# A GNN and mixture-of-experts layer on one core: unused slots of the run list name 108 zero rows in turn instead of one

### Which function is being tuned?

```python
# x (12500, 256), src and dst (200000,), edge_weight (200000,); src is the row that a message is added to
def gnn(x, edge_row, edge_col, edge_val, weight, b):
    h = jnp.matmul(x, weight)
    msgs = edge_val[:, None] * h[edge_col]
    return jax.ops.segment_sum(msgs, edge_row, num_segments=12500) + b

def reference(...):
    x = x + gnn(_layernorm(x), src, dst, edge_weight, L0_gnn_weight, L0_gnn_b)
    # ffn: a second layer norm, a router, the top 2 of 8 experts (256 -> 512 -> 256), weighted sum
    x = x + ffn(_layernorm(x)[None], ...)[0]
    return x
```

### What was edited?

`fill` stays zero in the place and weight words, but an iota on GpSimd writes row numbers into the index words: within each 27 runs of the fill the 108 slots name the rows 12545 to 12652, in turn. `FILLW` is 324, so `SPARES` is 324 / 12 x 4 = 108. `h_rows` grows by these 108 rows, which are written with zeros from the tile `empty`. Row 0 and the spare rows are stored under a semaphore of their own, for which GpSimd waits before the first gather, and the fill waits for the iota.

```diff
+SPARES = FILLW // RW * RUN
-    h_rows = nc.dram_tensor("h_rows", (NT * P + 1, D), F32).ap()
+    h_rows = nc.dram_tensor("h_rows", (NT * P + 1 + SPARES, D), F32).ap()
...
-            sp.wait_ge(s_zero, 1)
+            sp.wait_ge(s_spread, 1)
             fill_grid = runs_out.rearrange("(p t) w -> p (t w)", p=P)
             for k in range(FILLS):
                 sp.dma_start(fill_grid[:, k * FILLW:(k + 1) * FILLW], fill).then_inc(s_fill, 16)
-
-            sp.dma_start(h_rows[0:1, :], fill[0:1, 0:D]).then_inc(s_fill, 16)
...
             sp.wait_ge(s_zero, 2)
+            sp.dma_start(h_rows[0:1, :], empty[0:1, 0, 0:D].bitcast(F32)).then_inc(s_spare, 16)
+            sp.dma_start(h_rows[NT * P + 1:NT * P + 1 + SPARES, :], empty[0:SPARES, 0, 0:D].bitcast(F32)).then_inc(s_spare, 16)
...
+            pool.wait_ge(s_zero, 1)
+            g.iota(fill.rearrange("p (r w c) -> p r w c", w=3, c=RUN)[:, :, 0, :], [[RUN, FILLW // RW], [1, RUN]], base=NT * P + 1,
+                   channel_multiplier=0, allow_small_or_imprecise_dtypes=True).then_inc(s_spread, 1)
...
-            pool.wait_ge(s_fill, 16 * (FILLS + 1))
+            pool.wait_ge(s_fill, 16 * FILLS)
...
             for b in range(2):
                 pool.wait_ge(s_hst[b], 16 * PAIRS // 2 * BODIES)
+            pool.wait_ge(s_spare, 32)
```

More of the change, by code:

```diff
@@ L87 @@
 FILLW = NRUN * RW // (P * FILLS)
+assert FILLW % RW == 0
+SPARES = FILLW // RW * RUN
+assert SPARES <= P
 ECAP = (-(-NODES // EROWS) + 1) * EROWS
@@ L413, in gnn_moe @@
         s_cast, s_left = sem("s_cast"), sem("s_left")
+        s_spread, s_spare = sem("s_spread"), sem("s_spare")
         s_fill, s_zero, s_zeroed = sem("s_fill"), sem("s_zero"), sem("s_zeroed")
@@ L1138, in _ @@
             sort_chunks(0)
-            act.wait_ge(s_fill, 16 * (FILLS + 1))
+            act.wait_ge(s_fill, 16 * FILLS)
             load_weights(1)
```

### Where does the old version spend its time?

How to read it: one execution, slowest core, us unless ns; L and a number is a source line. 1 busy time by engine, 2 the same in 40 slices (tenths; PEclk the granted TensorE clock), 3 DMA queues, 4 the chain that set the end, 5 groups by cost and what they waited for, 6 DMA issues and landing times.

```text
span 4172.3 us, 63951 instructions
## 1 busy us (share of the span) xinstructions
PE 3070.3 (74%) x15820; PEld 1977.2 (47%) x15821; DVE 2712.1 (65%) x6680; ACT 895.1 (21%) x1785; POOL 2854.1 (68%) x2581
## 2 busy tenths in 40 slices
PE   4876888848777777787777777767774445999994
PEld 3654566533333333333333333333333445888984
DVE  8898999955555555555555555555547775777773
ACT  2544444410000000000000000000003663444441
POOL 0576887777777777777777777777762775555553
PEclk8988999975666766656676666666655556999997
DMA  1132111103333333333333333333388334555556
GB/s 65 59 115 84 39 38 38 37 25 105 104 105 102 105 104 104 103 105 105 102 106 105 106 106 105 106 106 106 105 81 204 130 107 110 91 91 91 93 92 163
DMA packets 222063, 401.28 MB, mean 96 GB/s; under 512 B 53272, under 2 KB 154445, under 8 KB 219461
## 3 DMA queue, kind: packets, MB, share of 16 engines
q0 software_dynamic: 136320, 282.90, 29.0%
q1 hardware_dynamic: 78020, 100.02, 8.0%
q10 hardware_dynamic: 7552, 16.78, 1.2%
HBM read 303.88 MB, written 108.56 MB: 99 GB/s over the span
## 4 chain that ended last, share of the span: by engine, by line
PE 59%; issue 18%; DVE 10%; POOL 5%; DMA 2%; ACT 2%; DVEq 2%; POOLq 0%; ACTq 0%; SPq 0%
PE psum L912 36%; PE psum L956 11%; PE psum L800 4%; POOL expert_in L702 3%; DVE lohot L1581 2%; PE psum L787 2%; PE psum L822 2%; ACT place L1012 1%; PE psum L782 1%; DMA sums<-rows,node_st 1%; PE psum L788 1%; DVE acc L1590 1%; PE psum L967 1%; POOL runs_out L663 1%; DVEq L462 1%
## 5 line engine op out<-in xcount | busy, mean ns | idle before, releaser
L912 PE MATMUL psum<-rows,lohot 128*128 128x256 f32 x3456 | 1627.6, 594 | 593.0 <-DVE lohot L1581 336.0
L687 POOL DMA_INDIRECT rows<-h_rows,fold x1728 | 1673.7, 969 | 548.3 <-issue 473.3
L912 PEld LDWEIGHTS psum<-rows,lohot 128*128 128x128 f32 x3456 | 797.9, 274 | 1398.9 <-DVE lohot L1581 717.2
L1590 DVE TENSOR_TENSOR acc<-acc,psum 128x256 f32 x1728 | 728.4, 422 | 861.3 <-PE psum L912 850.1
L663 POOL DMA_INDIRECT runs_out<-rec_out,addr x420 | 612.0, 1457 | 302.5 <-issue 296.6
L1581 DVE TENSOR_SCALAR lohot<-ramp,fold 128x128 f32<-128x128 f32 x1728 | 618.0, 364 | 134.8 <-issue 127.6
L726 POOL DMA_INDIRECT sums<-rows,node_st x212 | 334.2, 1576 | 295.4 <-DVE rows L1854 213.2
L1166 ACT CAST fold<-psum 128x32 int32<-128x32 f32 x54 | 10.0, 186 | 2107.3 <-PE psum L895 2069.6
L702 POOL DMA_INDIRECT expert_in<-rows,slot_st x196 | 226.6, 1156 | 125.9 <-issue 63.0
L800 PE MATMUL psum<-lovals,rows 128*128 128x192 bf16 x3136 | 285.6, 247 | 23.1 <-DVE lovals L1512 23.1
L956 PE MATMUL psum<-acc,late 128*128 x2544 | 286.6, 273 | 6.8 <-DVE late L1839 6.8
(11 more groups left out here) (265 smaller groups left out, 2640.1 us busy)
## 6 DMA issues: line engine op xcount, KB each, us to landing
rows<-h_rows,fold POOLq DMA_INDIRECT x1728, 2.8
late<-expert_in SPq DMA_DIRECT2D x106, 260.0 KB, 3.2
sums<-acc SPq DMA_DIRECT2D x7, 1792.0 KB, 15.8
out_dram<-sums SPq DMA_DIRECT2D x4, 3125.0 KB, 27.2
acc<-in_x_dram SPq DMA_DIRECT2D x13, 896.0 KB
h_rows<-late SPq DMA_DIRECT2D x42, 256.0 KB, 2.9
acc<-in_L_ffn_W_dram ACTq DMA_DIRECT2D x16, 512.0 KB, 9.0
weight_pairs<-acc ACTq DMA_DIRECT2D x8, 1024.0 KB
```

The lines of the kernel that those rows point to most:

```text
L687: pool.indirect_dma_start(out=rows[:, slot_k, :], out_offset=None, in_=h_rows[:, :], in_offset=bass.IndirectOffsetOnAxis(ap=rec_idx[:, b, ...
L912: mm(bank[k % 4][:, 0:D], pick[:, k % 4, :], rows[:, k % PER, :], start=True, stop=True).then_inc(s_sum, 1)
L1590: v.tensor_tensor(at, at, bank[k % 4][:, 0:D], ALU.add).then_inc(s_acc, 1)
```

### How long did it take before?

| | |
|---|---|
| time, median of 3 runs | 4171.56 us (4166.47 to 4174.03) |
| the profiled execution's own time | 4174.04 us |
| its span in the profile | 4172.3 us |
| GpSimd busy | 2854.1 us (68%), of it the gathers (L687) 1673.7 us, 1728 of 969 ns |
| TensorE busy | 3070.3 us (74%), of it the tiles' products (L912) 1627.6 us |
| VectorE busy | 2712.1 us (65%) |
| gather queue (q0) | 136320 packets, 282.90 MB |

### Did it help?

The kernel now needs 0.75% less time.

| | before | after |
|---|---|---|
| time, median | 4170.82 us (4 runs, 4166.47 to 4174.03) | 4139.54 us (4 runs, 4137.61 to 4140.3) |
| ratio to before | | 0.9925, 95% interval 0.9908 to 0.9942 |
| the profiled execution's span | 4172.3 us | 4135.9 us |

The kernel is 31 us faster. In the span 36 us are gone; 32.8 us of them lie in the gather stage, whose last addition now ends at 3133.5 us instead of 3166.3. The other 3.6 us lie behind that stage, which takes 1006.0 us in the profile before and 1002.4 us after.

A forecast was written before the change was run, and what follows sets the result against it. GpSimd's issuing (1.26 us per gather) bounds most of the gather stage, repeated reads of row 0 its end. Starting the last gather 15 us earlier and finishing 16 us sooner behind it saves 31 us: 4141 us, 4132 to 4154 in 8 of 10 cases.

The forecast's parts named there:

- Another limit than issue at the end of the list: Gather stage from 3022 us on: not GpSimd's issuing but slow transfers set the pace, 1.435 us per gather instead of 1.26.
- The same row, not something else there: Last 86 gathers: reading row 0 over and over slows transfers; with 108 rows in turn they land like the tiles before.
- the rival of the prediction: End of gather stage: 108 rows lie too close together to be faster, gain vanishes, 4172 us; within 0.2% had chance 0.05.
- The sum: End of gather stage: last gather starts 15 us earlier, last addition follows it 16 us sooner, together 31 us.
- TensorE's low clock wouldn't hold the stage: End of gather stage: TensorE at its lower clock level, 0.50, leaves about the pace of 1.26 us per gather possible.
- Partly filled tiles gain nothing: Gather stage ahead of its end: spreading unused slots of partly filled tiles gains nothing, as issue hides them.
- The price at the start: Kernel start: the index table costs one short GpSimd instruction while VectorE idles 2.74 us for edge loads, so nothing.

### Why was the prediction right?

**The main cause.** The kernel became 31 us faster (4170.82 to 4139.54 us) because the 80 gathers at the end of the list, which no edge fills, no longer read one row of DRAM 128 times each. With all 1728 tiles made to read one row, the gathers started 1.677 us apart and the kernel took 4850.96 us; with rows spread, GpSimd's issuing sets 1.26 us. In the kernel before, the 80 tiles came at the same slow pace, 1.67 us, and 80 x (1.67 - 1.26) = 33 us; the stage's last addition moved from 3166.3 to 3133.5 us, 32.8 us.

**Another limit than issue at the end of the list: right.** The prediction read this from two rows of the profile before. Over the end of the list the DMA engines were busier (0.82 of the time) and moved less (79 GB/s, against 106 GB/s at 0.37 busy ahead of it), and the time from issue to landing rose from 2.8 to 18.2 us. A tile's transfers have the same number and size in both stretches, so what they read was the suspect; the runs told next show that it was the cause. GpSimd's own instruction stayed at 0.957 us through both, so its busy time tells nothing of this. The Trainium skill's page Perfetto Trace Analysis says in its section "DMA Instruction — SWDGE (GPSIMD)" that the profiler's end of such an instruction is the end of descriptor generation and not of the data's movement; the trace agrees, with 0.957 us on GpSimd both where the data landed after 2.8 us and where it took 18.2.

**The same row, not something else there: right, and shown.** The prediction said that reading one row over and over makes the transfers slow. With the unused slots all naming one other row the kernel took 4168.22 us, as before the change, although every other edit was in place; with two neighbouring rows in turn it took 4136.06 us, the whole gain (the kernel before took 4168.11 us on that chip). So the rival of the prediction, that 108 rows lie too close together to help, falls by a wide margin. Whether it counts how often a row is read, or that one read of it follows right on another, isn't separated, and what in the memory or on the way to it holds back repeated reads of one row isn't shown. An effect that may be related is in the Trainium skill, page DMA: Bandwidth & Descriptors, section "Latency and other measured facts": DMA copies whose rows lie 4 or 8 MiB apart ran at about half the rate of those with a padded pitch, by an unverified inference there because the streams meet in the same memory channel. No run here varies the pitch.

**The sum: right in both parts.** Forecast were 15 us from the last gather starting earlier (3129 us, measured 3128.5, against 3143.9) and 16 us from the shorter way from it to the last addition (6 us, measured 5.0, against 22.4). The measured parts are 15.4 and 17.4 us. The count was loose: the prediction spoke of 86 tiles that no edge fills, of which 6 do hold edges (the edges fill 1648 of the 1728 tiles); the sum didn't suffer, because it ran over the time of the whole stretch and not over a price per tile.

**TensorE's low clock wouldn't hold the stage: right.** The prediction held that the lower level leaves a pace of about 1.26 us possible. The granted clock was 0.50 in the slow stretch (1.2 GHz throughout) and is 0.64 there now, a mix of the two levels, as ahead of it; so the whole stretch at the lower level was not tried. What a tile asks of TensorE there fits, at 1.19 us for its two products, in the kernel before:

```profile
3128.54 1.19 PE L912 MATMUL psum<-rows,lohot 128*128 128x256 f32 x2 [0.54 <-issue]
```

Nor did the clock make the slow pace. With all tiles on one row it was 1.677 us at a clock of 0.57, while in the kernel before 50 us at the same 0.57, from 2850 us on, ran at 1.26 us.

**Partly filled tiles gain nothing: right.** The prediction put the unused slots in the tiles ahead of the end at nothing, as issue hides them. With the 108 rows in the last 81 tiles alone, and row 0 in every unused slot before them, the kernel took 4134.69 us, 33 us under the 4168.11 us of the kernel before on that chip. Such a tile has about 70 unused slots on the mean (1713 runs of 4 over 98 tiles); at 1.677 us for 128 reads of one row these are some 0.9 us, an estimate, and GpSimd needs 1.26 us to issue the tile.

**The price at the start: right.** The prediction put the index table at nothing. The new iota took 0.35 us on GpSimd, and VectorE's wait for the edge loads fell by about as much (2.74 to 2.37 us); what followed it started at 11.64 us in both.

### What carries over to other kernels?

Padding indices that all pointed to one dummy row were not free here: give unused slots several rows in turn; in this kernel two were enough. The sign of it was a high DMA share (0.82) at low GB/s (79), with landing times that climbed (2.8 to 18.2 us) while the issuing engine's instruction kept its length (0.957 us). The gain is bounded by the next limit, here the 1.26 us in which GpSimd issues a gather, so it was worth 0.4 us per unused tile and nothing in tiles that issue already hides.

### What did the runs show of the hardware?

- Gathers of 128 rows of 1 KB that all name the same row, through a whole stage, come at one per 1.677 us, 78 to 80 GB/s, with the DMA engines busy 0.87 to 0.93. That is one read of the row per 13.1 ns (1.677 us / 128), all 16 engines together. With two neighbouring rows in turn the pace is GpSimd's own, 1.26 us, at a DMA share of 0.32, no more than the 0.35 with 108 rows; the limit of two rows lies at or below that and wasn't reached.
- The DMA share is not a measure of what is moved. It includes the time that slow reads take: over the unused tiles one row took 0.98 of the engines for 78 GB/s, two rows 0.32 for 105 GB/s.
